# Weights cast and transposed by transfers, and one recurrence moved behind the first FFN units

## What was changed

- The FFN weights are no longer loaded, transposed by TensorE and evicted by ScalarE. GpSimd issues transfers that cast them from float32 to bf16 into a tensor in DRAM (`cast_weights`), and the SP queue issues sixteen transposing transfers from there into `wT`.
- The third recurrence (`wkv(2)`) moves from ahead of the first mixture to behind unit 1, the fourth from behind unit 3 to behind unit 5. Within a recurrence the first scan stands ahead of the product with v.
- Each quarter has its own mixture: transposes back, residual and statistics are done for one quarter at a time.
- In the front the decay row comes first, the statistics of the second half come later, and ScalarE applies their normalisation. Other lists follow: GpSimd's fills, the banks of the group sums, the order of projections and units, the number of TensorE's filler products.

The diff, cut to its core:

```diff
-WARM_FIRST = 12
-WARM_FFN = 8
+WARM_FIRST = 9
+WARM_SECOND = 3
+WARM_THIRD = 8
+WARM_FFN = 10
-    MIX_BANK = (2, 3, 4)
+    MIX_BANK = (2, 3, 7)
+        wgu_b = nc.dram_tensor("wgu_b", (2 * H, C), BF16)
+        wp_b = nc.dram_tensor("wp_b", (C, H), BF16)
...  SP
-            sp.dma_start(wgu_raw[:, g, :, :], wgu_t[g]).then_inc(in_wgu[g], 16)
             sp.dma_start(ctx_sb[:, TPC:TILES, :], ctx_t[:, TPC:TILES, :]).then_inc(in_ctx[1], 16)
-            for g in ROW_GROUPS[1:]:
-                sp.dma_start(wgu_raw[:, g, :, :], wgu_t[g]).then_inc(in_wgu[g], 16)
-            sp.dma_start(wp_raw[:, :, :], wp_t).then_inc(in_wp, 16)
+            for p in range(GU_PAIRS):
+                g = ROW_GROUPS[p]
+                sp.wait_ge(wgu_cast[g], 16)
+                for a in range(CH):
+                    sp.dma_start(wT[:, p, a * 512:(a + 1) * 512], wgu_b[g * 512:(g + 1) * 512, a * P:(a + 1) * P],
+                                 transpose=True).then_inc(in_wT[p], 16)
+            sp.wait_ge(wp_cast, 16)
+            for ht in range(HT):
+                p, o = GU_PAIRS + ht // 4, (ht % 4) * C
+                sp.dma_start(wT[:, p, o:o + C], wp_b[:, ht * P:(ht + 1) * P], transpose=True).then_inc(in_wT[p], 16)
...  GpSimd
+            def cast_weights(g):
+                pool.dma_start(wgu_b_rows[g], wgu_rows[g]).then_inc(wgu_cast[g], 16)
+
+            cast_weights(ROW_GROUPS[0])
+            cast_weights(ROW_GROUPS[1])
...
+            pool.memset(masked_bias[:, :], -MASKED).then_inc(edges_ready, 1)
+            for g in ROW_GROUPS[2:]:
+                cast_weights(g)
+            pool.dma_start(wp_b[:, :], w_proj).then_inc(wp_cast, 16)
+            power_and_shift(0, TPC, TPC, 2)
...  ScalarE
-            weights_in(0)
+            act.preload_act_table_set("natural_log_exp_and_others")
             mask_in()
-            weights_in(1)
-            front_values(1)
+            front_value(1, 0)
+            front_value(1, 1)
+            invert(0)
             scales_in(0)
-            invert(0)
+            scales_in(1)
+            invert(1)
+            scales_in(2)
+            ln_apply(0, TPC, TPC, 2)
             front_key(CH)
+            ln_apply(1, 0, TPC, 1)
...  TensorE
+            def dummies(n, bank):
+
+                for _ in range(n):
+                    pe.matmul(ps[:, bank, :], warm[:, 0:P], warm[:, 0:512], start=True, stop=True)
...
-            keep_warm(WARM_FFN, 4, wabs)
+            pe.wait_ge(G_ready, CHUNKS * CH)
+            dummies(WARM_FFN, 0)
             gate_up(0)
             gate_up(1)
             linear_weight()
             bias_back()
             gate_up(2)
-            gate_up(3)
             project(0)
             unit_squares(0)
+            gate_up(3)
             project(1)
             unit_squares(1)
-            gate_up(4)
-            gate_up(5)
             project(2)
             unit_squares(2)
             project(3)
+            gate_up(4)
             unit_squares(3)
+            gate_up(5)
+            project(4)
             gate_up(6)
             unit_squares(4)
+            project(5)
+            unit_squares(5)
+            y_back(1)
             gate_up(7)
-            y_back(1)
-            unit_squares(5)
-            project(4)
-            project(5)
+            project(6)
             unit_squares(6)
             second_half_xT(0)
-            project(6)
+            project(7)
+            unit_squares(7)
+            gate_up(8)
+            y_back(2)
+            gate_up(9)
+            project(8)
+            gate_up(10)
             second_half_xT(1)
-            unit_squares(7)
-            project(7)
-            gate_up(8)
-            gate_up(9)
-            gate_up(10)
-            project(8)
+            project(9)
...  VectorE
+            dve.wait_ge(in_w, 16)
+            dve.tensor_scalar(ngrow[:, :], wu_rows[0:1, :], -1.0, 0.0, ALU.mult, ALU.min).then_inc(guard_row, 1)
             ln_stats(0, 0, TPC)
             ln_apply(0, 0, TPC, 1)
             dve.wait_ge(cols_ps, 1)
-            dve.tensor_scalar(ngrow[:, :], w_row[:, :], -1.0, 0.0, ALU.mult, ALU.min).then_inc(guard_row, 1)
...
-            ln_stats(0, TPC, TPC)
             wkv(0)
             weights_abs(0)
-            ln_apply(0, TPC, TPC, 2)
             weights_abs(1)
             wkv(1)
-            weights_abs(2)
             wkv_out(0)
             wkv_out(1)
-            wkv(2)
-            weights_abs(3)
+            ln_stats(0, TPC, TPC)
+            weights_abs(2)
             mix_out(0)
             ln_stats(1, 0, TPC)
+            weights_abs(3)
+            quant(0)
             weights_abs(4)
             weights_abs(5)
-            quant(0)
             quant(1)
             xn_low(0)
             xn_low(1)
...
                 if n == 1:
                     quant(3)
+                    wkv(2)
                 if n == 3:
                     quant(4)
                     wkv_out(2)
+                    quant(5)
+                if n == 5:
                     wkv(3)
-                if n == 5:
-                    quant(5)
                     wkv_out(3)
+                    mix_out(1)
+                    ln_stats(1, PARTS[1][0], 2)
+                if n == 6:
+                    part_apply(1, 1)
                 if n == 7:
-                    for q in range(1, 3):
-                        mix_out(q)
-                        ln_stats(1, PARTS[q][0], 2)
-                    for q in range(1, 3):
-                        part_apply(1, q)
                     xn_low(CH)
-                    xn_low(CH + 1)
                     mean_square(0)
                     ffn_coef(0)
                     ffn_out(0)
+                    mix_out(2)
+                    ln_stats(1, PARTS[2][0], 2)
+                if n == 8:
+                    part_apply(1, 2)
+                if n == 9:
+                    xn_low(CH + 1)
```

More of the change, by code:

```diff
@@ L98, in gated_blocks @@
         masked_bias = sb("masked_bias", [P, 1])
-        wcol, ucol = ps[:, 6, 0:CH], ps[:, 6, CH:2 * CH]
+        wu_cols = ps[:, 6, 0:2 * CH].rearrange("p (c k) -> p k c", k=2)
+        wcol, ucol = wu_cols[:, 0, :], wu_cols[:, 1, :]
         gate_cols, wls_col = ps[:, 1, 4:8], ps[:, 1, 8:9]
@@ L161, in gated_blocks @@
         xq = wabs[:, 0:2, :]
+        warm = sil[:, 1, :].bitcast(BF16)
         res = xs
@@ L166, in gated_blocks @@
         in_ctx = [sem("in_ctx0"), sem("in_ctx1")]
-        in_wgu = [sem(f"in_wgu{i}") for i in range(RG)]
-        in_wp = sem("in_wp")
+        wgu_cast = [sem(f"wgu_cast{i}") for i in range(RG)]
+        wp_cast = sem("wp_cast")
+        in_wT = [sem(f"in_wT{i}") for i in range(PAIRS)]
         in_wlin = sem("in_wlin")
+        in_w = sem("in_w")
         in_rows = sem("in_rows")
+        warm_ready = sem("warm_ready")
         in_mask = sem("in_mask")
@@ L265, in gated_blocks @@
         out_t = out.rearrange("b t c -> (b t) c").rearrange("(i p) c -> p i c", p=P)
-        wgu_t = w_gate_up.rearrange("(g r p) c -> g p r c", g=RG, p=P)
-        wp_t = w_proj.rearrange("(d p) h -> p d h", p=P)
+        wgu_rows = w_gate_up.rearrange("(g r) c -> g r c", g=RG)
+        wgu_b_rows = wgu_b.rearrange("(g r) c -> g r c", g=RG)
         wlin_t = w_lin.rearrange("(o p) i -> p o i", p=P)
@@ L379, in _ @@
             power(0, 0, TPC, 1)
+            pool.memset(dec[:, :, :], 1.0).then_inc(dec_0, 1)
+            pool.wait_ge(dec_0, 1)
+            pool.memset(dec.rearrange("p c (b t) -> p c b t", t=T + 1)[:, :, :, 0:1], 0.0).then_inc(dec_0, 1)
             pool.wait_ge(dec_0, 2)
@@ L417, in _ @@
             part_power(1, 1)
+            rms_power(0)
             part_power(1, 2)
-            rms_power(0)
             part_power(2, 0)
@@ L454, in _, with front_value @@
             act.activation(tg[:, :], gate_cols, ACT.Tanh).then_inc(tg_ready, 1)
[L455 to L460, removed]
+            def front_value(h, c):
+                act.wait_ge(vT_ready, CH * h + c + 1)
+                act.activation(ctxT[:, c, h * CT:(h + 1) * CT], ps[:, 2 + c, :], ACT.Copy).then_inc(ctxT_ready, 1)
             def front_key(k):
@@ L500, in mask_in @@
             def mask_in():
-                act.wait_ge(const_ready, 1)
+                act.wait_ge(edges_ready, 2)
                 act.wait_ge(mask_ps_ready, 1)
@@ L504, in mask_in @@
                                bias=masked_bias[:, 0:1]).then_inc(mask_ready, 1)
-            front_values(0)
+            front_value(0, 0)
             act.wait_ge(cols_ready, 2)
@@ L613, in _ @@
                 if n == 5:
+                    project_weight(1)
+                if n in (3, 5):
                     act.preload_act_table_set("natural_log_exp_and_others")
-                    invert(3)
+                    invert(2 + n // 5)
                     act.preload_act_table_set("silu_and_others")
                 if n == 7:
+                    xn_high(CH)
                     square(n)
-                    xn_high(CH)
+                if n == HT + 1:
```

(97 more changed lines are left out.)

58 lines of the change are left out of this document (18 added, 40 removed).

## What the kernel has to compute

```python
x = x + tanh(g_xattn[0]) * wkv(w, u, layernorm(x), ctx)        # recurrence over the 64 tokens
x = x + tanh(g_ffn[0])   * ternary_ffn(layernorm(x))           # 256 -> 2 x 1024 -> 256
x = x + tanh(g_xattn[1]) * attention(layernorm(x), ctx, mask)
x = x + tanh(g_ffn[1])   * fp8_linear(layernorm(x))            # 256 -> 256
...
def ternary_quant(w):                                          # groups of 64 inputs
    w = w.astype(bfloat16)
    scale = clip(mean(abs(w_g)), 1e-8)
    return clip(round(w_g / scale), -1, 1) * scale
gu = x @ ternary_quant(w_gate_up).T;  gate, up = split(gu)
hn = rms_norm(silu(gate) * up);       out = hn @ ternary_quant(w_proj).T
```

## Baseline

| | before |
|---|---|
| median of two runs | 152.16 us (152.0 to 152.31) |
| the profiled execution's own time | 152.47 us |
| its span in the trace | 150.7 us |
| TensorE (PE) busy | 128.9 us (86%) |
| VectorE (DVE) busy | 112.3 us (75%) |
| ScalarE (ACT) busy | 72.3 us (48%) |
| GpSimd (POOL) busy | 33.1 us (22%) |
| chain that ended last | PE 60%, DVE 25%, ACT 4%, issue 4% |

### One profiled run, no edit

One profiled execution on the slowest core, in us unless ns is written; L12 is line 12 of the kernel. 1 busy time (PEld: TensorE's weight loads), 2 busy tenths in 40 slices (PEclk: granted clock), 3 DMA queues, 4 the chain that ended last, 5 costly groups with the idle time before them and its releaser, 6 DMA issues.

```text
span 150.7 us, 2226 instructions
## 1 busy us (share of the span) xinstructions
PE 128.9 (86%) x801; PEld 96.0 (64%) x801; DVE 112.3 (75%) x265; ACT 72.3 (48%) x112; POOL 33.1 (22%) x56
## 2 busy tenths in 40 slices
PE   5589799544199999999999999999999997869691
PEld 6447667422063559497789898899888944533570
DVE  1580999799999999999583699347877186986950
ACT  3245587939871680449703144755243611337231
POOL 7404300002700000000040223602135832332000
PEclk9999999995559999999999999999999999999999
DMA  5999900000000000000000000000000000000044
GB/s 146 248 359 351 347 17 0 2 0 0 0 0 0 0 7 0 0 0 0 0 4 0 0 2 4 0 0 0 4 0 0 2 0 0 0 0 4 0 141 139
DMA packets 5897, 6.70 MB, mean 44 GB/s; under 512 B 250, under 2 KB 5630, under 8 KB 5886
## 3 DMA queue, kind: packets, MB, share of 16 engines
q1 hardware_dynamic: 5872, 6.55, 13.4%
q10 hardware_dynamic: 14, 0.00, 0.0%
HBM read 5.51 MB, written 1.05 MB: 44 GB/s over the span
## 4 chain that ended last, share of the span: by engine, by line
PE 60%; DVE 25%; issue 4%; ACT 4%; POOL 3%; DMA 2%; SPq 0%; DVEq 0%; ACTq 0%
PE ps L836 10%; PE ps L837 9%; PE ps L860 9%; PE ps L852 7%; PE ps L690 3%; PE ps L696 3%; PE ps L872 3%; PE ps L1073 3%; DVE stats L1099 2%; DVE xs L1146 2%; DMA xs<-in_x_dram 2%; DVE xn L1111 2%; PE ps L717 2%; PE ps L678 2%; PE ps L906 2%
## 5 line engine op out<-in xcount | busy, mean ns | idle before, releaser
L836 PE MATMUL ps<-xhi,wT 128*128 128x256 f16 (+1 forms) x96 | 26.4, 308 | 0.4 <-DVE xlo L1180 0.3
L837 PE MATMUL ps<-xlo,wT 128*128 128x256 f16 (+1 forms) x96 | 26.4, 308 | 0.0
L540 ACT ACTIVATE sil<-ps 128x512 f32<-128x512 f32 x16 | 9.6, 597 | 21.4 <-PE ps L837 21.4
L852 PE MATMUL ps<-wscale,wgu_raw 128*128 128x256 f32 x64 | 15.4, 385 | 0.3 <-ACT wscale L554 0.3
L860 PE MATMUL ps<-wscale,sums 128*128 128x256 f32 x64 | 15.2, 382 | 0.0
L1099 DVE BATCH_NORM_STATS2 stats<-xs 128x6 f32<-128x256 f32 x32 | 12.2, 411 | 3.2 <-DMA xs<-in_x_dram 2.8
L1111 DVE TENSOR_SCALAR xn<-xs,mv,rstd 128x256 f32<-128x256 f32 x28 | 10.9, 443 | 3.9 <-POOL rstd L370 3.8
L369 POOL TENSOR_SCALAR ve<-mv 128x2 f32<-128x2 f32 (+1 forms) x10 | 2.0, 201 | 51.6 <-DVE mv L1105 51.5
L852 PEld LDWEIGHTS ps<-wscale,wgu_raw 128*128 128x128 f32 x64 | 11.7, 190 | 2.2 <-issue 0.8
L836 PEld LDWEIGHTS ps<-xhi,wT 128*128 128x128 bf16 x96 | 9.6, 100 | 5.2 <-issue 1.1
L860 PEld LDWEIGHTS ps<-wscale,sums 128*128 128x128 f32 x64 | 11.7, 190 | 1.4
(11 more groups left out here) (166 smaller groups left out, 270.3 us busy)
## 6 DMA issues: line engine op xcount, KB each, us to landing
wgu_raw<-in_L_ffn_w_gate_up_dram SPq DMA_DIRECT2D x4, 512.0 KB, 8.7
ctx_sb<-in_ctx_dram SPq DMA_DIRECT2D x2, 512.0 KB, 7.9
wp_raw<-in_L_ffn_w_proj_dram SPq DMA_DIRECT2D x1, 1024.0 KB, 10.0
out_dram<-xs SPq DMA_DIRECT2D x4, 256.0 KB, 2.1
xs<-in_x_dram SPq DMA_DIRECT2D x2, 256.0 KB, 3.0
xs<-in_x_dram SPq DMA_DIRECT2D x1, 512.0 KB, 7.4
wlin_raw<-in_L_ffn_weight_dram SPq DMA_DIRECT2D x1, 256.0 KB, 8.8
w_row<-in_L_xattn_w_dram ACTq DMA_DIRECT2D x1, 1.0 KB
```

The source lines that it names most:

```text
L540: act.activation(sil[:, n % 2, :], ps[:, gu_bank(n, 0), :], ACT.Silu).then_inc(sil_ready, 1)
L836: pe.matmul(out, w, xhi[:, h, c, cols], start=(c == 0), stop=False)
L837: mm = pe.matmul(out, w, xlo[:, h, c, cols], start=False, stop=(c == CH - 1))
L852: mm = pe.matmul(ps[:, i // 2, o:o + C], h0[:, j, i * P:(i + 1) * P], wpf[:, j // 4, (j % 4) * C:(j % 4 + 1) * C], start=(j == 0 and i % 2 ...
```

## Timing with the edit

The kernel now needs 3.5% more time.

The changed kernel takes 158.57 us (median of 11 runs, 156.39 to 161.82) against 152.49 us for the kernel before in the same sessions (median of 10): a ratio of 1.0353 with a 95% interval of 1.0307 to 1.04. It is slower.

A forecast was written before the change was run, and what follows sets the result against it. VectorE was taken to decide from 15 us to the end of the first units. The sum was 152.2 - 5.5 + 3.4 + 0.6 = 150.7 us, range 147.0 to 155.8.

The forecast's parts named there:

- The 4.5 us: Ahead of the first gate product: the third recurrence, 28.49 to 33.04 us, leaves that stretch, so 4.5 us less.
- 5.5 us off the first gate product: In the front: work leaving and entering, plus an earlier first recurrence, together bring the first gate product 5.5 us earlier.
- The first recurrence was to start 1.2 us earlier: In the front: the decay row is made first, so the first recurrence was estimated to start 1.2 us earlier.
- decides all of the front: From 15 us to the end of the first units: VectorE decides, working almost without a gap until 71.4 us.
- the 1.38 us of normalisation: Ahead of the first gate product: the second half's normalisation, 1.38 us, leaves this stretch and goes to ScalarE.
- Most returns ... I put 3.4 us on it: Between units 1 and 2: the recurrence makes TensorE wait for products of units 2 to 6; 3.4 us lost.
- The last mixture ... and two sets of transposes ... 0.6: Around unit 8: the last mixture precedes its product and two sets of transposes move behind it; 0.6 us lost.
- had room: TensorE's weight transposes and ScalarE's evictions go, but both engines had room; no term in the sum.
- The way to the other side: Weights: first two pairs land 5 us after VectorE wants them (about 18 us), the chain shifts; time about 155.7 us.

## Looking back

### Why the kernel became slower, and where the prediction went wrong

Here the front is everything ahead of the first gate product of the FFN units, and the second sums are the sums of squares behind unit 11.

The change moved work out of the front and won 3.3 us there, and it lost 9.1 us in the units. The stretch from the first gate product to the second sums grew from 54.28 to 63.41 us. Before, TensorE was busy without a pause from 60.6 us to the second sums; in the changed kernel it waits 2.08, 1.38, 0.90 and 1.95 us ahead of projections, and VectorE waits 1.04, 2.14 and 3.22 us for TensorE, where it used to wait once, 1.64 us.

The main cause is the new order of the units and mixtures. With this order alone, the weights and the third recurrence as before, that stretch took 62.47 us, 8.2 us more, and the whole kernel 163.56 us (3.3 us of that in a front whose lists had not changed; why stays open). In the kernel before, the products of units 1, 2 and 3 all stand ahead of the projection of unit 0, so that the projection's inputs and VectorE's next inputs are there when wanted. In the new order the projection of unit 0 stands ahead of the product of unit 3, the squares of unit 7 behind its projection, and the last mixture directly ahead of VectorE's product of unit 8. The 3.5 us lost behind unit 8 come with the order alone: that stretch took 19.55 us with it and in the changed kernel, 16.09 us before and with only the recurrence moved.

What single places are worth is known in part. With only the product of unit 3 put back ahead of the first projection the changed kernel went from 158.57 to 155.76 us (from 3.5% to 2.0% over the kernel before), and with the last mixture moved ahead as well to 154.36 (1.1%). In the profiles both places together give back 3.1 of the 9.1 us, and unit 8's projection still waits 1.65 us. That the squares' place has a share is only argued: the mean square of the first half was ready 1.2 us ahead of unit 8 before, and is ready 0.2 us behind its start now.

The late recurrence costs by itself too: moved alone it made the kernel 2.8% slower. The 4.5 us leave the front, of which 2.25 arrived at the first gate product; then unit 4 waits 4.22 us for weights quantised behind the recurrence, and the sixteen products of units 4 and 5 take 6.39 us instead of 3.63 at a granted clock of 0.58. Up to unit 8 it lost 6.7 us alone, the order alone 4.7, the whole change 5.7. So in that part either would have been enough, and the changed kernel with the whole of the old order was not run. The losses of the parts do not add up: 6.7, 8.2 and about 0 us in the units by recurrence, order and transfers alone, 9.1 us together. That they fill the same waits would fit this, but is not shown.

The prediction, step by step:

- "5.5 us off the first gate product": right in direction, 3.3 measured. The other kernels with the same lists in the front had it between 41.7 and 43.8 us, so this number spreads by some 2 us. Two terms were wrong. The first recurrence was to start 1.2 us earlier and started at 15.08 against 15.03, because TensorE waited 3.57 us for the first context load, which landed 8.9 us after its issue; why so late stays open, since with the transfers alone, next to the same casts, the context loads took a median of 7.9 us as before. And VectorE waited 1.69 us for the last transposed weights: it no longer decides all of the front, as the prediction had it; from 18.4 to 37.6 us the transposes do. The 4.5 us of recurrence and the 1.38 us of normalisation did leave.
- "Most returns ... I put 3.4 us on it": this is the step that failed most. The stretch from the first gate product to unit 8 measured 5.7 us more. The prediction reckoned with the third recurrence's work on VectorE, less what vanishing waits would give back, and put nothing on the new order of products and projections, which alone took 4.7 us there. It also left out TensorE's clock behind a wait: after 2.08 us without work the first projection took 3.65 us, 1.7 more than at full clock. Not every wait costs this: with the order alone the same projection waited 1.84 us and took 1.96.
- "The last mixture ... and two sets of transposes ... 0.6": measured 3.5 us behind unit 8. The wait of 1.95 us at unit 8's projection had no term, and the mixture stood ahead of that product before too, only earlier on VectorE's list. The two sets of transposes alone take about 1.1 us of TensorE there, by the starts of what follows them.
- TensorE's weight transposes were put at nothing, because the engine "had room". Without them the transfers alone cost 2.0%: from 25 to 35 us TensorE's granted clock is 0.50 (0.98 before), a decay product takes 2.07 us against 1.12, and VectorE waits 2.63 us for an inversion that stands behind it on ScalarE's list. Filler transposes in the same places brought the product back to 1.12 us and the first gate product 1.6 of the lost 2.8 us earlier, in one profile of each.
- The way to the other side that was named, the first two pairs of weights landing 5 us late, did not come. Only the last pair was late, by 1.69 us.

### What to carry to other kernels

- Work moved off an engine's list may have held something else up: TensorE's weight transposes did not decide the time, and yet with them, or with fillers in their place, its clock was full for the products that did. Look at the granted clock of the stretch from which work is taken.
- When two engines feed each other unit by unit, the lead of one over the other is what hides the waits. Before an order is changed, check for each consumer whether its producer still stands at least one unit ahead on the other list.
- A list of work moved from a stretch bound by VectorE into one where TensorE has no pause is not free because both engines are under 100%: price it by what TensorE waits for, and by its clock after the wait.

### What the runs showed of the hardware

- A transposing transfer holds the SP queue for 1.24 to 1.27 us, whether it moves 128 KB (512 rows of 128 bf16 values, gate and up weights) or 64 KB (256 rows, projection weights); only the first one behind the wait for the later casts took 3.86. From the first to the end of the last of the sixteen it is 28 us, of which about 5 (an estimate: four transposes of 1.27 us from 8.48, then a wait to 18.44) are that wait. At 128 KB per 1.27 us one queue moves about 103 GB/s, at 64 KB per 1.24 us about 53. The Trainium skill, page "Advanced Engine Details and Errata", section "X-Bar Transpose (TRN2)", says that transposing transfers are as fast as regular ones and expects 350 to 400 GB/s. This trace differs, at these sizes, and the measurement decides.
- The same list in the front does not always take the same time. In the kernel before, the second decay product started at 14.15 us and took 1.12 us; with the new unit order alone, whose lists are the same up to there, it started at 14.13 us and took 2.07, and the first gate product came 3.3 us later. The clock row from 10 to 20 us reads 1.00 in both, so it does not tell why.
